# A graph convolution block: the order of the setup ahead of the first sample, and the rows of a scratch in DRAM

### What does this kernel compute?

```python
xm = x.mean(axis=2)
def subset(Ai, c1w, c1b, c2w, c2b, c3w, c3b, rw, rb):        # three of them
    inp = _conv1x1(rw, rb, x)
    x1 = jnp.einsum('rc,ncv->nrv', c1w, xm) + c1b[:, None]
    x2 = jnp.einsum('rc,ncv->nrv', c2w, xm) + c2b[:, None]
    m = jnp.tanh(x1[:, :, :, None] - x2[:, :, None, :])
    Af = jnp.einsum('or,nruv->nouv', c3w, m) + c3b[:, None, None]
    Af = Af * alpha[0] + Ai[None, None]
    return jnp.einsum('ncuv,nctv->nctu', Af, inp)             # the graph product
y = jax.vmap(subset)(A, ...).sum(0)
y = jax.nn.relu(gbn_s[:, None, None] * y + gbn_b[:, None, None] + x)
# two branches: 1x1 to 64 channels, relu, 5-tap convolution over time (dilation 1 and 2);
# one of 1x1, relu, max over 3 steps; one of 1x1; each with scale and bias
out = relu(concatenate([branch0, branch1, pooled, plain], axis=1) + x)
```

### Which lines change?

TensorE begins once rw is split (`rw_split`), ScalarE rounds the first slice of x once it is loaded, and SyncE begins its loop without a wait; the wait for `setup_done` moves to the places that need it (projections, tanh, SyncE's step 0). VectorE's setup of w3, w2 and the rest moves into slots 8, 13 and 18 of step -1. GpSimd clears yT in VectorE's place. The loads of the third sample move into step 0. Of the scratch only row 51 of a half is filled (one row of ones, instead of 13 rows), and each read of an eighth is two transfers of 52 rows instead of one of 128.

```diff
@@ -327,9 +327,12 @@
                 elif m >= 0:
                     sp.wait_ge(tr_full[1], m * TRB + TR_S2 + old // 2 + 1)
                 slot = eighth(h, r, e)[1]
-                dst = inpT[:, slot, :, :].rearrange("k (g i) t -> k g (i t)", g=4)
-                src = iscr[r, :, :, :].rearrange("k (g e i) t -> k g e (i t)", g=4, e=NE)[:, :, e]
-                sp.dma_start(dst, src).then_inc(inpT_loaded[slot], 16)
+
+                for cb in range(CB):
+                    rows = slice(HB * cb, HB * cb + KC)
+                    dst = inpT[rows, slot, :, :].rearrange("k (g i) t -> k g (i t)", g=4)
+                    src = iscr[r, rows, :, :].rearrange("k (g e i) t -> k g e (i t)", g=4, e=NE)[:, :, e]
+                    sp.dma_start(dst, src).then_inc(inpT_loaded[slot], 16)
 
             def store(n, r, w):
                 sp.wait_ge(outA_done, n * NW + w + 1)
@@ -350,9 +353,10 @@
                     for s, m, rm in graph_slots(q, n, r, head, tail):
                         for w in at(STORE_AT, s):
                             store(m, rm, w)
-                    for w in at(LOAD_AT, q) if more and n >= 1 else ():
+                    for w in at(LOAD_AT, q) if more and n >= 0 else ():
                         rm = before(r)
-                        sp.wait_ge(out_stored[rm][w], (h if r else h - 1) * 16 + 16)
+                        if n >= 1:
+                            sp.wait_ge(out_stored[rm][w], (h if r else h - 1) * 16 + 16)
                         load(n + 2, rm, w)
                 if ahead:
                     write_inp(n + 1, r1, NV3 - 1, 1)
@@ -373,19 +377,17 @@
                 sp.dma_start(dst, src).then_inc(rows_loaded, 16)
             for w in range(NW):
                 load(1, 1, w)
-            for w in range(NW):
-                load(2, 2, w)
-
-            fill = yT[:, :, :, :].rearrange("p b t i -> p (b t i)")[:, 0:(HB - KA) * T].rearrange("p (k t) -> p k t", t=T)
+
             sp.wait_ge(fill_set, 2)
             for r in range(NX):
                 for cb in range(CB):
-                    rows = slice(HB * cb + KA, HB * (cb + 1))
-                    sp.dma_start(iscr[r, rows, :, :].rearrange("k c t -> c k t"),
-                                 fill[:, 0:HB - KA, :]).then_inc(fill_rows, 16)
-            sp.wait_ge(fill_rows, 16 * NX * CB)
-            sp.wait_ge(setup_done, 1)
+                    sp.dma_start(iscr[r, HB * cb + KA, :, :],
+                                 yT[:, 0, 0:T // QW, :].rearrange("c a b -> c (a b)")).then_inc(fill_rows, 16)
             for n in range(-1, NS + 1):
+                if n == 0:
+
+                    sp.wait_ge(setup_done, 1)
+                    sp.wait_ge(fill_rows, 16 * NX * CB)
                 step(n, n // NX, n % NX, 0 <= n < NS, n >= 1, n + 1 < NS, n + 2 < NS)
             for r in range(NX):
                 for w in range(NW):
@@ -430,6 +432,10 @@
                     for i in at(XSUM_AT, q) if ahead else ():
                         x_sum(n + 1, h1, r1, i)
 
+            nc.gpsimd.memset(yT[:, :, :, :], 0.0).then_inc(fill_set, 1)
+            pool.wait_ge(fill_set, 1)
+
+            nc.gpsimd.memset(yT[:, 0, 0:T // QW, :], 1.0).then_inc(fill_set, 1)
             x_low(0, 0, 0)
             all_samples(pool, step)
 
@@ -540,6 +546,8 @@
                         if not k and more:
                             x_high(n + 2, h2, r2, 0)
                     if ahead and q == TANH_AT:
+                        if n < 0:
+                            act.wait_ge(setup_done, 1)
                         tanh(n + 1)
                     for s, m, rm in graph_slots(q, n, r, head, tail):
                         for k in at(YH_AT, s):
@@ -553,8 +561,9 @@
                         for w in at(OUTB_AT, s):
                             outB(m, w, xb[rm])
 
-            act.wait_ge(setup_done, 1)
             x_high(0, 0, 0, 0)
+
+            act.wait_ge(rw_split, 1)
             all_samples(act, step)
 
         @block.vector
@@ -567,10 +576,6 @@
                 dve.wait_ge(setup_step, steps[0])
 
             nc.vector.memset(mbd[:, :], 0.0).then_inc(blocks_cleared, 1)
-            nc.vector.memset(yT[:, :, :, :], 0.0).then_inc(fill_set, 1)
-            dve.wait_ge(fill_set, 1)
-
-            nc.vector.memset(yT[:, 0, 0:T // QW, :], 1.0).then_inc(fill_set, 1)
             nc.vector.memset(hh[:, :, :].bitcast(F32), 0.0)
             nc.vector.memset(hl[:, :, :].bitcast(F32), 0.0)
             nc.vector.memset(mf[:, :], 0.0)
@@ -599,29 +604,34 @@
             high_low(rwh[:, :, :].rearrange("p a b -> p (a b)"), rwl[:, :, :].rearrange("p a b -> p (a b)"),
                      st_rw).then_inc(rw_split, 1)
 
-            dve.wait_ge(consts_loaded, 4 * 16)
-            dve.wait_ge(rows_loaded, 32)
-            w = st_w3.rearrange("k (a o) -> k a o", a=CB)
-            then(nc.vector.tensor_tensor(w, w, row(R_W3, 2 * P).unsqueeze(1).to_broadcast([P, CB, 2 * P]), ALU.mult))
-            high_low(w3h[:, :, :].rearrange("p a b -> p (a b)"), w3l[:, :, :].rearrange("p a b -> p (a b)"), st_w3)
-            for br in range(BR):
-                cols = st_w2[:, br * SHIFTS * P:(br + 1) * SHIFTS * P].rearrange("p (a o) -> p a o", o=CH)
-                scale = row(R_S2 + br * CH, CH).unsqueeze(1).to_broadcast([P, 2 * SHIFTS, CH])
-                ins = nc.vector.tensor_tensor(cols, cols, scale, ALU.mult)
-            then(ins)
-            high_low(w2h[:, :, :].rearrange("p a b -> p (a b)"), w2l[:, :, :].rearrange("p a b -> p (a b)"), st_w2)
-            nc.vector.tensor_scalar(c3T[0:KM - 2, :], c3T[0:KM - 2, :], vec[0:KM - 2, V_AL:V_AL + 1], None, ALU.mult)
+
+            def setup_w3():
+                dve.wait_ge(consts_loaded, 4 * 16)
+                dve.wait_ge(rows_loaded, 32)
+                w = st_w3.rearrange("k (a o) -> k a o", a=CB)
+                then(nc.vector.tensor_tensor(w, w, row(R_W3, 2 * P).unsqueeze(1).to_broadcast([P, CB, 2 * P]), ALU.mult))
+                high_low(w3h[:, :, :].rearrange("p a b -> p (a b)"), w3l[:, :, :].rearrange("p a b -> p (a b)"), st_w3)
+
+            def setup_w2():
+                for br in range(BR):
+                    cols = st_w2[:, br * SHIFTS * P:(br + 1) * SHIFTS * P].rearrange("p (a o) -> p a o", o=CH)
+                    scale = row(R_S2 + br * CH, CH).unsqueeze(1).to_broadcast([P, 2 * SHIFTS, CH])
+                    ins = nc.vector.tensor_tensor(cols, cols, scale, ALU.mult)
+                then(ins)
+                high_low(w2h[:, :, :].rearrange("p a b -> p (a b)"), w2l[:, :, :].rearrange("p a b -> p (a b)"), st_w2)
 
             def fused_bias(dst, s, b, bb):
                 nc.vector.scalar_tensor_tensor(der[:, dst:dst + 1], vec[:, b:b + 1], vec[:, s:s + 1],
                                                vec[:, bb:bb + 1], ALU.mult, ALU.add)
 
-            fused_bias(D_H, V_S1, V_B1, V_BB1)
-            fused_bias(D_A, V_S2, V_B2, V_BB2)
-            fused_bias(D_M, V_SM, V_BM, V_BBM)
-            fused_bias(D_B, V_SO, V_BO, V_BBO)
-            nc.vector.tensor_tensor(der[:, D_D:D_D + 1], vec[:, V_C1:V_C1 + 1], vec[:, V_C2:V_C2 + 1],
-                                    ALU.subtract).then_inc(setup_done, 1)
+            def setup_rest():
+                nc.vector.tensor_scalar(c3T[0:KM - 2, :], c3T[0:KM - 2, :], vec[0:KM - 2, V_AL:V_AL + 1], None, ALU.mult)
+                fused_bias(D_H, V_S1, V_B1, V_BB1)
+                fused_bias(D_A, V_S2, V_B2, V_BB2)
+                fused_bias(D_M, V_SM, V_BM, V_BBM)
+                fused_bias(D_B, V_SO, V_BO, V_BBO)
+                nc.vector.tensor_tensor(der[:, D_D:D_D + 1], vec[:, V_C1:V_C1 + 1], vec[:, V_C2:V_C2 + 1],
+                                        ALU.subtract).then_inc(setup_done, 1)
 
             def mean(n):
                 dve.wait_ge(acc_step, n * NACC + NACC)
@@ -736,6 +746,12 @@
 
             def step(n, h, r, head, tail, ahead, more):
                 for q in range(NU):
+                    if n < 0 and q == 8:
+                        setup_w3()
+                    if n < 0 and q == 13:
+                        setup_w2()
+                    if n < 0 and q == 18:
+                        setup_rest()
                     if ahead and q in DVE_UNITS:
                         take_s1(n + 1, q)
                     for j in at(TOP_OUT, q) if head else ():
@@ -823,7 +839,7 @@
                         pe.wait_ge(odd_taken[cb], n * (NE // 2) + e // 2)
                     if some((n - 1) * NW + convs_before(q, cb)):
                         pe.wait_ge(conv_added[cb], (n - 1) * NW + convs_before(q, cb))
-                pe.wait_ge(inpT_loaded[slot], count * 16 + 16)
+                pe.wait_ge(inpT_loaded[slot], count * 16 * CB + 16 * CB)
                 pe.sem_inc(graph_begun, 1)
                 for i in range(4):
                     for g in range(4):
@@ -873,6 +889,8 @@
                     for e in at(S2_AT, q) if head else ():
                         s2(n, h, r, e, q)
```

(4 more changed lines are left out.)

### Where does the old version spend its time?

How to read it: one execution, slowest core, us unless ns; L and a number is a source line. 1 busy time by engine, 2 the same in 40 slices (tenths; PEclk the granted TensorE clock), 3 DMA queues, 4 the chain that set the end, 5 groups by cost and what they waited for, 6 DMA issues and landing times.

```text
span 3590.1 us, 108734 instructions
## 1 busy us (share of the span) xinstructions
PE 3503.9 (98%) x45792; PEld 3274.9 (91%) x45792; DVE 2801.2 (78%) x4783; ACT 2484.1 (69%) x4513; POOL 1314.1 (37%) x1012
## 2 busy tenths in 40 slices
PE   5999999999999999999999999999999999999996
PEld 5899999999999999999999999999999999999995
DVE  4677887788778887888778877888788878887787
ACT  3666776677767776777667766777677767776774
POOL 2343334333343334333433334333433343334330
PEclk9999999999999999999999999999999999999997
DMA  8888888888888898888888888889888888888973
GB/s 247 267 273 264 253 278 273 276 253 271 284 271 259 270 282 275 268 267 278 271 274 254 274 270 264 261 270 283 276 266 269 278 273 276 259 279 271 280 237 109
DMA packets 928529, 951.67 MB, mean 265 GB/s; under 512 B 20294, under 2 KB 657195, under 8 KB 928048
## 3 DMA queue, kind: packets, MB, share of 16 engines
q1 hardware_dynamic: 928048, 944.72, 84.7%
HBM read 511.71 MB, written 432.93 MB: 263 GB/s over the span
## 4 chain that ended last, share of the span: by engine, by line
PE 95%; DVE 1%; SPq 1%; DMA 1%; issue 1%; POOL 0%; ACT 0%; DVEq 0%; POOLq 0%; ACTq 0%
PE ps_inp L773 17%; PE ps_inp L774 16%; PE ps_inp L775 16%; PE ps_c L831 6%; PE ps_tr L831 6%; PE ps_tr L809 5%; PE ps_c L774 4%; PE ps_c L773 4%; PE ps_c L775 4%; PE ps_h L773 4%; PE ps_m L773 3%; PE ps_h L775 3%; PE ps_m L775 3%; PE ps_h L774 3%; PE ps_m L774 3%; PE ps_tr L796 1%
## 5 line engine op out<-in xcount | busy, mean ns | idle before, releaser
L773 PE MATMUL ps_inp<-x_high,rw_high 128*128 128x384 f32 (+1 forms) x3456 | 1169.8, 338 | 38.7 <-POOL x_low L398 33.9
L775 PE MATMUL ps_inp<-x_high,rw_low 128*128 128x384 f32 (+1 forms) x3456 | 1135.1, 328 | 0.0
L774 PE MATMUL ps_inp<-x_low,rw_high 128*128 128x384 f32 (+1 forms) x3456 | 1134.4, 328 | 0.0
L454 ACT ACTIVATE inp<-ps_inp,derived 128x384 f32<-128x384 f32 (+1 forms) x960 | 550.5, 574 | 607.7 <-PE ps_inp L775 603.5
L398 POOL TENSOR_TENSOR x_low<-x,x_high 128x768 fp32r<-128x768 f32 (+1 forms) x288 | 614.3, 2133 | 908.8 <-ACT x_high L445 908.8
L416 POOL TENSOR_TENSOR h_low<-h,h_high 128x272 fp32r<-128x272 f32 x384 | 254.4, 668 | 1341.4 <-DVE h_high L697 1341.4
L773 PEld LDWEIGHTS ps_inp<-x_high,rw_high 128*128 128x128 f32 x3456 | 651.6, 189 | 98.0 <-issue 79.6
L647 DVE TENSOR_SCALAR inp<-ps_inp,derived 128x384 f32<-128x384 f32 (+1 forms) x768 | 441.6, 575 | 305.6 <-PE ps_inp L775 280.6
L502 ACT ACTIVATE h<-ps_h,derived 64x136 f32<-64x136 f32 x1536 | 565.8, 368 | 147.8 <-PE ps_h L775 129.2
L774 PEld LDWEIGHTS ps_inp<-x_low,rw_high 128*128 128x128 f32 x3456 | 652.5, 189 | 3.2 <-issue 3.1
L775 PEld LDWEIGHTS ps_inp<-x_high,rw_low 128*128 128x128 f32 x3456 | 651.0, 188 | 0.1
(11 more groups left out here) (66 smaller groups left out, 5848.8 us busy)
## 6 DMA issues: line engine op xcount, KB each, us to landing
inpT<-inp_by_row SPq DMA_DIRECT2D x384, 1024.0 KB, 8.4
inp_by_row<-inp SPq DMA_DIRECT2D x480, 576.0 KB, 6.3
x<-in_x SPq DMA_DIRECT2D x96, 748.0 KB, 8.4
out<-x SPq DMA_DIRECT2D x96, 748.0 KB, 8.2
inp_by_row<-inp SPq DMA_DIRECT2D x96, 384.0 KB, 4.7
x<-in_x SPq DMA_DIRECT2D x48, 680.0 KB, 4.8
out<-x SPq DMA_DIRECT2D x48, 680.0 KB, 4.9
inp_by_row<-yT SPq DMA_DIRECT2D x6, 832.0 KB, 8.4
```

The source lines that it names most:

```text
L454: nc.scalar.activation(staged(k, b), ps_s[q % 2][:, 0:vs * T].rearrange("c (v t) -> c v t", t=T), ACT.Identity, bias=der[:, D_IN + b:D_IN ...
L773: nc.tensor.matmul(out, w[0], a[0], start=first, stop=False)
L774: nc.tensor.matmul(out, w[0], a[1], start=False, stop=False)
L775: return nc.tensor.matmul(out, w[1], a[0], start=False, stop=last)
```

### How fast was the old version?

| | before |
|---|---|
| median of 3 runs | 3588.32 us (3587.22 to 3590.71) |
| profiled execution | 3591.93 us, span 3590.1 us |
| TensorE matmul busy | 3503.9 us (98%) |
| VectorE, ScalarE, GpSimd busy | 78%, 69%, 37% |
| x_high, mean of one | 1515 ns |
| mean DMA rate | 265 GB/s |
| chain of waits from 38.55 us: transfer of the fill, yT to inp_by_row | 7.42 us |
| reads of inpT | 384 of 1024 KB, 8.4 us to landing |

### What happened to the run time?

Change in run time: +2.0%.

The changed kernel takes 3657.9 us (median; 3654.8 to 3671.4) against 3587.98 us: a ratio of 1.0204, 95% interval 1.0187 to 1.022. It is 2% slower, 70 us, where 0.4% faster was forecast.

What follows compares the result with a forecast made beforehand. TensorE, busy 98% of the time, was taken to bound the kernel over most of the span. 3588.3 - 14.5 (earlier first convolution) - 1 (fill's transfer) = 3573 us, 8 in 10 between 3568 and 3582.

Steps and rivals of the forecast that it cites:

- The start: At the beginning, TensorE's wait for x_low: first convolution near 18.5 instead of 33 us, 14.5 us earlier.
- another 1 us: At the beginning: the fill's transfer, 7.42 us of the chain of waits before the first stores of inp, saves 1 us.
- the chain: Start, VectorE, ScalarE and GpSimd leading to TensorE: rw_low near 17.4, first slice rounded 16.8, subtracted 18.3, TensorE near 18.5 us.
- GpSimd's subtraction of that slice: At the start: 512 of the 1,280 elements of 3.67 us, so 1.5 us, done at 18.3 us.
- the open point: At the start, GpSimd's unmeasured clearing of yT: hidden at 6.88 us; at 23.5 us only 7 us are gained.
- Behind the beginning I expect nothing.: After the start: reads of inpT lose 24 of 128 rows, but TensorE does not wait for them; no gain.
- The rival: Reads of inpT: 52-row transfers land 3 us later, stall TensorE 1 us in each of 48 samples, 3621 us; slower 0.07.

Runs made afterwards that it cites:

- run 13: Not a run's label: "run" is a verb here; a kernel on 13 DMA engines without pairs 32 partitions apart was not run, so no time exists.

### Why was the prediction wrong?

**The start: right in its gain, not in each term.** The forecast was that TensorE begins its first convolution 14.5 us earlier, once it waits for its own weights and the first slice of x, and that another 1 us comes from a transfer that no longer stands ahead of the first stores. TensorE begins 15.3 us earlier (17.7 against 33.0 us), and with the new start alone the kernel took 3573.9 us against 3590.0, 16 us less; the 1 us was not measured by itself. Two terms of the chain were off and partly cancelled. ScalarE was to load its table after the sample's arrival and have the first slice rounded at 16.8 us; it loaded the table (1.28 us) at 0.73 us, while x was still on its way, and was done at 14.9. GpSimd's subtraction of that slice was to take 1.5 us and took 2.6; it began while VectorE's split of rw ran on to 16.2 us, and the next slice, half as large again, took 2.2. VectorE's clears began at 2.2 us, not 3.4, so its weights too were ready earlier than forecast (16.2 against 17.4 us), but they were not what TensorE waited for last. GpSimd's clearing of yT, the open point, took 6.92 us, as on VectorE, and was hidden.

**The step that failed: "Behind the beginning I expect nothing."** I argued that each read of inpT loses 24 of 128 rows, and that TensorE does not wait for these reads because they are issued 10 us or more before use. Both hold in the trace of the kernel before: between 200 and 3500 us they were issued at least 10.5 us ahead and had landed at least 2.6 us before use. The kernel lost 84 us all the same: with the changed start and reads of 128 rows it took 3573.9 us, with reads of two times 52 rows 3657.9. A shorter transfer was taken for a cheaper one. Its bytes fell by 19%, but a 2 KB packet rose from 84 to 145 ns in the median, so the time of all of them over all engines rose from 21.2 to 21.8 ms, and that fell on 13 engines instead of 16. Whoever shared these engines paid, and no term of the sum stood for that.

**The main cause** of the measured outcome is therefore how the 52-row reads reach the engines and SBUF. They run on 13 of 16 DMA engines, and reads that write partitions 32 apart in the same half at the same time are slow: two kernels whose reads differ only in the rows, 0 to 63 or 32 to 95 (the other rows keep old numbers), took 158 and 84 ns a packet. Two transfers of 64 rows, which use all 16 engines, took 3807.9 us (234 us over one transfer of 128 rows, some 100 of them from a lower granted clock, 0.967 in the mean); one of 104 rows, on 13 engines with both halves spanned, 3639.8; two of 128 rows with half the columns each, 3558.1. So neither the number of transfers nor idle engines alone explain it. That dropping rows saved the busy engines no bytes is arithmetic: 832 KB over 13 engines is 64 KB each, as 1024 KB over 16 were. Two things stay open. Which engine takes which rows is supposed (neighbouring ones, by which 10 of the 13 engines of a 52-row read have a partner 32 partitions off) and not read. And I did not run 13 engines without such pairs, so the price of the idle three by themselves is not known.

The Trainium skill, "SBUF — State Buffer", section "Door 1: The DMA port swizzle", says that partitions 32 apart within a half of 64 share one of 16 ports, and partitions 64 apart do not; a port carries about 27 GB/s. From that figure of the page, two engines on one port need an estimated 150 ns for 2 KB each; the traces of the slow forms have medians of 139 to 158, so they agree. The Trainium skill, "DMA: Bandwidth & Descriptors", section "The descriptor swizzle", says that a 128-partition transfer gives each engine a port of its own, which agrees with 84 ns.

**Where TensorE felt it.** Hardly at the reads, for which it waited 3.2 us between 200 and 3500 us. In that stretch its idle time, in pieces of over 150 ns, rose from 12.4 to 61.1 us. Some 30 of the 49 us more are stretches with no wait for a semaphore before them, 38.9 against 8.4 us; all 36 of them end 1.2 to 1.8 us after a 16 KB packet of the instruction queue had landed, so TensorE stood, by this timing, without instructions, which came late over DMA engines that also carried the reads. The rest are mostly the stores of the convolution's result: they landed in 7.8 us instead of 6.3, VectorE and ScalarE waited 54.5 us instead of 3.4 for the staging buffer that they free, and TensorE 15.0 us for VectorE. ScalarE also waited 17.7 us for x instead of 0; its loads landed as fast as before (7.9 against 7.8 us), but were issued behind the stores of the output, for which SyncE waited 237 us instead of 180. Beside the idle time, TensorE's same matmuls took 25 us longer with reads of 52 rows than with reads of 128, at a mean granted clock of 0.990 against 0.994. The slack that I checked was that of the read; the slack that broke was that of its neighbours, data and instructions, on DMA engines that were already 87% busy.

**The rival had the right mechanism and the wrong path.** I had named "two transfers of 52 rows spread worse over the DMA engines", land 3 us later and stall TensorE by 1 us in each sample, 3621 us, as the strongest way to the other side, and gave all of slower 7%. They landed 2.8 us later: from the issue of the first of a pair to the last count of their semaphore before use, 11.2 us in the median against 8.4. But that lateness still fitted into the slack, the loss came through the neighbours, and it was 1.75 us in each sample. With a DMA share of 0.87 and reads that no longer covered all partitions, the rival deserved far more.

### What carries over to other kernels?

Before cutting rows from a transfer on a busy DMA queue, ask how its rows divide among the engines and which partitions they write at the same time; bytes are the wrong price. Here 128 rows, a fifth of them useless, beat the 104 useful ones. Look at the share and the rate together: a rate that falls (271 to 243 GB/s) at a share that does not (0.87 to 0.88) means dearer packets, and the wait shows up at transfers that were not changed, the loading of instructions among them, where the profile names no wait at all. And measure the parts of a two-part change apart: the start was worth 16 us, and the other part hid it.

### What was not expected of the hardware?

A read of 1 MB sent as two transfers of 128 rows and half the columns made the kernel 16 us faster than as one (3558.1 against 3573.9 us), with 97 instead of 108 ns a packet; the cause was not isolated. Nearly the same 3557 us came with half the bytes read, so that seems to be the level at which TensorE alone sets the time.

TensorE's idle time without any wait grew from 8.4 to 38.9 us as the DMA engines' packets became slower, each such stretch ending 1.2 to 1.8 us after a packet of instructions.

VectorE's split of w2 took 2.89 us in the kernel after, where it ran beside a subtraction on GpSimd, against 0.96 us before, where GpSimd stood still. Before, then after:

```profile
28.31 0.96 DVE L583 TENSOR_TENSOR w_low<-inpT,w_high 128x768 fp32r<-128x768 f32 x1
```
```profile
28.14 2.89 DVE L588 TENSOR_TENSOR w_low<-inpT,w_high 128x768 fp32r<-128x768 f32 x1
...
27.61 2.62 POOL L400 TENSOR_TENSOR x_low<-x,x_high 128x768 fp32r<-128x768 f32 x1 [7.58 <-ACT x_high L451]
```

Work moved next to GpSimd's should not be priced from a row in which GpSimd was idle.
